# Both f16 halves of the turned rows made straight from PSUM, in a kernel of an adaLN block with linear attention

### What does this kernel compute?

```python
# per batch b of 2: x is 2048 x 256, 16 heads of 16, chunks of 64 tokens
mod = silu(c) @ wmod                           # sa, ca, ga, sb, cb, gb
h = layernorm(x) * (1 + ca) + sa
q, k, v, g = h @ Wq.T + bq, h @ Wk.T + bk, h @ Wv.T + bv, sigmoid(h @ Wg.T + bg)
q, k = elu(rope(q)) + 1, elu(rope(k)) + 1      # positions are tokens of the sequence
S, Z = 0, 0
for chunk in chunks:                           # per head
    S = S + k[chunk].T @ v[chunk];  Z = Z + k[chunk].sum(0)
    o[chunk] = g[chunk] * (q[chunk] @ S) / (q[chunk] @ Z + 1e-6)
x = x + ga * (o @ Wo.T + bo)                   # |ga|, |gb| at least 0.25
h = layernorm(x) * (1 + cb) + sb
wu, wg, wd = ternary(W_up), ternary(W_gate), ternary(W_down)   # clip(round(w / s), -1, 1) * s, s = mean(|w|) + 1e-8
x = x + gb * ((silu(h @ wu.T) * (h @ wg.T)) @ wd.T)
```

### What does the change do?

The f32 copy in SBUF goes. ScalarE writes the high half straight from the PSUM bank (`rows_high`), and VectorE makes the low half from the same bank and the high half in one instruction (`rows_low`), for all eight groups. So a turn bank comes free with the low half. GpSimd makes no low halves of these rows any more. The loads are put in another order (x tiles 1 to 3 earlier, the down weights last), six filler products move ahead of the first turn, and the lists of all engines are laid out anew. The diff is cut; what is left out is more of such moves in the lists.

```diff
-        n1_turned, h32_made, n1_hi_made, n1_lo_first, n1_lo_made = [
-            sem(n) for n in ("n1_turned", "h32_made", "n1_hi_made", "n1_lo_first", "n1_lo_made")]
+        n1_turned, n1_hi_made, n1_lo_made = [sem(n) for n in ("n1_turned", "n1_hi_made", "n1_lo_made")]
...
-        rows_split = lambda k: (n1_lo_made, k) if k else (n1_lo_first, 1)
+        rows_split = lambda k: (n1_lo_made, k + 1)
...
             load_x(ORDER[0])
+            load_x(ORDER[1])
             sp.dma_start(small[:], small_t).then_inc(s_small, 16)
-            load_x(ORDER[1])
+            load_x(ORDER[2])
+            load_x(ORDER[3])
             load_modulation(0)
-            load_x(ORDER[2])
             load_modulation(1)
-            load_x(ORDER[3])
             sp.dma_start(wa32[:, :, K], w_k.rearrange("p (c n) -> p c n", c=DC)).then_inc(s_wk, 16)
             sp.dma_start(wa32[:, :, V], w_v.rearrange("p (c n) -> p c n", c=DC)).then_inc(s_wv, 16)
+            load_x(ORDER[4])
             load_biases()
-            load_x(ORDER[4])
             load_x(ORDER[5])
             sp.dma_start(wa32[:, :, 2 * D:4 * D], w_qg.rearrange("p (c n) -> p c n", c=DC)).then_inc(s_wqg, 16)
-            load_x(ORDER[6])
+            sp.dma_start(wmod[:].rearrange("p c n -> p (c n)"), w_mod_b).then_inc(s_wmod_b, 16)
             load_rope(0)
-            sp.dma_start(wmod[:].rearrange("p c n -> p (c n)"), w_mod_b).then_inc(s_wmod_b, 16)
             load_x(ORDER[7])
             sp.dma_start(wf32[:, 0], w_up).then_inc(s_wf[0], 16)
+            load_x(ORDER[6])
             load_rope(1)
-            sp.dma_start(wf32[:, 2], w_down).then_inc(s_wf[2], 16)
             sp.dma_start(wmod_t2[:].rearrange("p c n -> p (c n)"), w_mod_t2).then_inc(s_wmod_t2, 16)
+            sp.dma_start(wo32[:].rearrange("p c n -> p (c n)"), w_out).then_inc(s_wo, 16)
             sp.dma_start(wf32[:, 1], w_gate).then_inc(s_wf[1], 16)
             sp.dma_start(mask[:].rearrange("p c n -> p (c n)"), mask_t).then_inc(s_mask, 16)
-            sp.dma_start(wo32[:].rearrange("p c n -> p (c n)"), w_out).then_inc(s_wo, 16)
             sp.dma_start(bo_rows[:], b_out.broadcast_to([P, D])).then_inc(s_wo, 16)
+            sp.dma_start(wf32[:, 2], w_down).then_inc(s_wf[2], 16)
...
-            def norm_low(k):
-
-                pool.wait_ge(n1_hi_made, k + 1)
-                nc.gpsimd.tensor_tensor(n1_lo[:, ORDER[k]], h32[:, k % 2], n1_hi[:, ORDER[k]], ALU.subtract).then_inc(n1_lo_made, 1)
...
             norm_factors(0)
             norm_factors(1)
             norm_factors(2)
-            norm_low(1)
             norm_factors(3)
-            norm_low(2)
             add_rope(0)
             add_rope(1)
-            norm_low(3)
-            norm_low(4)
             add_rope(2)
             add_rope(3)
             norm_factors(4)
-            norm_low(5)
             add_rope(4)
+            output_weights()
             add_rope(5)
-            norm_low(6)
-            norm_low(7)
+            bias_residual(0)
+            bias_residual(1)
             add_rope(6)
             add_rope(7)
-            bias_residual(0)
             add_state(0, 0)
             add_state(0, 1)
             add_state(0, 2)
             add_state(0, 3)
-            output_weights()
...
-            def copy_rows(k):
+            def rows_high(k):
 
                 act.wait_ge(n1_turned, k + 1)
-                if k >= 2:
-                    act.wait_ge(*rows_split(k - 2))
-                nc.scalar.activation(h32[:, k % 2], by_chunk(turn_bank["n", k]), ACT.Copy, scale=S_N).then_inc(h32_made, 1)
+                nc.scalar.activation(n1_hi[:, ORDER[k]], by_chunk(turn_bank["n", k]), ACT.Copy, scale=S_N).then_inc(n1_hi_made, 1)
...
+            normalise(0)
             condition()
-            normalise(0)
-            copy_rows(0)
             normalise(1)
+            rows_high(0)
+            rows_high(1)
+            normalise(2)
+            value_weights_high()
             key_weights_high()
-            value_weights_high()
-            copy_rows(1)
             bias_high(0)
-            normalise(2)
+            rows_high(2)
+            normalise(3)
             other_weights_high(0)
-            copy_rows(2)
             other_weights_high(1)
-            normalise(3)
+            rows_high(3)
             values(0)
-            scale_gates()
             normalise(4)
             normalise(5)
+            scale_gates()
+            values(1)
             exp(0)
-            copy_rows(3)
-            copy_rows(4)
+            exp(1)
             sign(0)
-            exp(1)
-            values(1)
             sum_abs(0)
+            values(2)
+            bias_high(1)
             sign(1)
-            bias_high(1)
-            values(2)
-            copy_rows(5)
             sum_abs(1)
+            values(6)
             exp(2)
             exp(3)
+            rows_high(4)
             gate_magnitudes()
-            values(6)
+            sign(2)
             normalise(6)
             normalise(7)
-            copy_rows(6)
-            sign(2)
-            sign(3)
             gate_tanh(0)
             exp(4)
-            copy_rows(7)
+            rows_high(5)
+            rows_high(6)
+            sign(3)
             exp(5)
+            rows_high(7)
...
-            def norm_high(k):
-
-                dve.wait_ge(h32_made, k + 1)
-                nc.vector.tensor_copy(n1_hi[:, ORDER[k]], h32[:, k % 2]).then_inc(n1_hi_made, 1)
-                if k == 0:
-                    dve.wait_ge(n1_hi_made, 1)
-                    nc.vector.tensor_tensor(n1_lo[:, ORDER[0]], h32[:, 0], n1_hi[:, ORDER[0]], ALU.subtract).then_inc(n1_lo_first, 1)
+            def rows_low(k):
+
+                dve.wait_ge(n1_hi_made, k + 1)
+                nc.vector.scalar_tensor_tensor(n1_lo[:, ORDER[k]], by_chunk(turn_bank["n", k]), S_N, n1_hi[:, ORDER[k]], ALU.mult,
+                                               ALU.subtract).then_inc(n1_lo_made, 1)
...
             tile_stats(0)
             mean_var(0)
-            spread_valid()
-            condition()
             tile_stats(1)
             mean_var(1)
+            condition()
+            tile_stats(2)
+            tile_stats(3)
+            mean_var(2)
+            scale_valid()
             modulation(0)
-            norm_high(0)
-            tile_stats(2)
             modulation(1)
-            tile_stats(3)
-            scale_valid()
-            mean_var(2)
-            key_weights_low()
+            rows_low(0)
+            rows_low(1)
             value_weights_low()
             add_bias(0)
+            key_weights_low()
+            bias_low(0)
             tile_stats(4)
-            bias_low(0)
-            norm_high(1)
             tile_stats(5)
+            spread_valid()
             mean_var(3)
-            norm_high(2)
             other_weights_low(0)
             other_weights_low(1)
             rotate(0)
+            rotate(1)
+            add_bias(1)
+            rows_low(2)
+            rows_low(3)
+            cut_above(0)
+            cut_above(1)
             gate_products()
-            rotate(1)
-            cut_above(0)
-            add_bias(1)
+            elu_one(0)
+            elu_one(1)
+            rotate(2)
+            rotate(3)
             tile_stats(6)
-            elu_one(0)
-            cut_above(1)
-            norm_high(3)
-            norm_high(4)
             tile_stats(7)
-            rotate(2)
-            elu_one(1)
-            rotate(3)
-            bias_low(1)
-            mean_var(4)
             cut_above(2)
             cut_above(3)
+            mean_var(4)
+            bias_low(1)
             second_modulation(0)
             elu_one(2)
-            norm_high(5)
             elu_one(3)
             rotate(4)
+            rows_low(4)
+            gate_signs()
+            cut_above(4)
             rotate(5)
-            norm_high(6)
+            output_bias()
+            rows_low(5)
             scales(0)
-            cut_above(4)
-            gate_signs()
             elu_one(4)
-            norm_high(7)
+            rows_low(6)
+            elu_one(5)
             rotate(6)
-            elu_one(5)
             rotate(7)
-            output_bias()
+            ternary(0)
+            rows_low(7)
...
             second_modulation(1)
+            normalise_second(0, 0)
+            normalise_second(0, 1)
             gate_num(1, 0)
             gate_num(1, 1)
             divide(1, 0)
             divide(1, 1)
-            normalise_second(0, 0)
-            normalise_second(0, 1)
             ternary(3)
...
                     kind, m = turns[n - 2]
-                    pe.wait_ge(*((h32_made, m + 1) if kind == "n" else (q_copied, m + 1)))
+                    pe.wait_ge(*((n1_lo_made, m + 1) if kind == "n" else (q_copied, m + 1)))
...
-                    pe.wait_ge(h32_made, GROUPS)
+                    pe.wait_ge(n1_lo_made, GROUPS)
...
-                    pe.wait_ge(h32_made, GROUPS)
```

(153 more changed lines are left out.)

### What did one profiled run look like?

One profiled execution on the slowest core, in us unless ns is written; L12 is line 12 of the kernel. 1 busy time (PEld: TensorE's weight loads), 2 busy tenths in 40 slices (PEclk: granted clock), 3 DMA queues, 4 the chain that ended last, 5 costly groups with the idle time before them and its releaser, 6 DMA issues.

```text
span 93.5 us, 2457 instructions; the slowest of 8 cores (92.7 to 93.5 us)
## 1 busy us (share of the span) xinstructions
PE 84.2 (90%) x938; PEld 72.9 (78%) x938; DVE 76.3 (82%) x195; ACT 61.2 (65%) x108; POOL 55.4 (59%) x64
## 2 busy tenths in 40 slices
PE   3308999899999999999999999999989999999960
PEld 3208996776888988888988897889968988888850
DVE  0195997999999999999879999999999775990560
ACT  5126284999899899999979847250764875964000
POOL 7233033599689859939898990685003148598420
PEclk9999999999999999999999999999999999999999
DMA  2979999999999300000000000000000000000033
GB/s 22 295 92 330 286 323 331 355 354 316 330 340 316 129 0 0 0 0 7 0 0 7 4 0 0 7 0 11 0 0 0 0 0 7 0 0 0 0 106 118
DMA packets 4419, 9.54 MB, mean 102 GB/s; under 512 B 436, under 2 KB 2100, under 8 KB 4024
## 3 DMA queue, kind: packets, MB, share of 16 engines
q1 hardware_dynamic: 4408, 9.40, 32.0%
HBM read 8.87 MB, written 0.52 MB: 101 GB/s over the span
## 4 chain that ended last, share of the span: by engine, by line
PE 81%; DVE 8%; DMA 4%; issue 2%; POOL 1%; ACT 1%; DVEq 0%
PE bank L1161 27%; PE bank L1330 8%; PE bank L1331 8%; PE bank L1130 7%; PE bank L1073 7%; PE bank L1174 5%; PE bank L1350 4%; PE bank L1348 4%; DMA x_sb<-in_x 4%; PE bank L1208 4%; PE bank L1105 2%; PE bank L1295 2%; DVE stats L687 2%; PE bank L1258 1%; PE bank L1229 1%
## 5 line engine op out<-in xcount | busy, mean ns | idle before, releaser
L356 POOL TENSOR_TENSOR turned<-turned 128x512 f32<-128x512 f32 x10 | 14.8, 1490 | 0.9 <-DVE turned L716 0.8
L1330 PE MATMUL bank<-n_hi,w 128*128 128x256 f16 x64 | 14.1, 272 | 0.3 <-DVE n_lo L922 0.3
L1331 PE MATMUL bank<-n_lo,w 128*128 128x256 f16 x64 | 14.1, 273 | 0.0
L362 POOL TENSOR_TENSOR n_lo<-o,n_hi 128x512 f16<-128x512 f32 x7 | 8.8, 1261 | 6.5 <-DVE n_hi L702 6.5
L1073 PE MATMUL bank<-mean_mat 128*128 128x128 f32 x66 | 11.2, 328 | 1.5 <-POOL mean_mat L332 1.5
L397 POOL TENSOR_TENSOR wa<-n 128x512 f16<-128x512 f32 x7 | 9.1, 1322 | 5.3 <-ACT n L588 5.3
L716 DVE TENSOR_TENSOR turned<-bank,rope 128x1024 f32<-128x1024 f32 x10 | 12.1, 1215 | 0.3
L1161 PE MATMUL bank<-wa_hi,n_hi 128*128 128x256 f16 x80 | 12.0, 273 | 0.0
L1161 PE MATMUL bank<-wa_hi,n_lo 128*128 128x256 f16 x80 | 12.0, 273 | 0.0
L1161 PE MATMUL bank<-wa_lo,n_hi 128*128 128x256 f16 x80 | 12.0, 273 | 0.0
L1073 PEld LDWEIGHTS bank<-mean_mat 128*128 128x128 f32 x66 | 10.3, 241 | 1.6 <-POOL mean_mat L332 1.5
(11 more groups left out here) (127 smaller groups left out, 199.3 us busy)
## 6 DMA issues: line engine op xcount, KB each, us to landing
x_sb<-in_x SPq DMA_DIRECT2D x8, 256.0 KB, 7.6
wf<-in_w_up SPq DMA_DIRECT2D x1, 1024.0 KB, 13.3
wf<-in_w_down SPq DMA_DIRECT2D x1, 1024.0 KB, 15.4
wf<-in_w_gate SPq DMA_DIRECT2D x1, 1024.0 KB, 18.6
wmod_t<-in_w_mod_a SPq DMA_DIRECT2D x2, 256.0 KB, 6.5
wa<-in_w_qg SPq DMA_DIRECT2D x1, 512.0 KB, 8.5
wmod<-in_w_mod_b SPq DMA_DIRECT2D x1, 512.0 KB, 9.2
wmod_t<-in_w_mod_t SPq DMA_DIRECT2D x1, 512.0 KB, 16.5
```

The costliest lines, as they stand in the source:

```text
L356: nc.gpsimd.tensor_tensor(pairs(rot[:, u % 2]), pairs(rot[:, u % 2]), pairs(neg[:, u % 2])[:, :, ::-1], ALU.add)\
L362: nc.gpsimd.tensor_tensor(n1_lo[:, ORDER[k]], h32[:, k % 2], n1_hi[:, ORDER[k]], ALU.subtract).then_inc(n1_lo_made, 1)
L1330: nc.tensor.matmul(dst[:, e], w[:, c, ee], h2_hi[:, i, c], start=c == 0, stop=False)
L1331: last = nc.tensor.matmul(dst[:, e], w[:, c, ee], h2_lo[:, i, c], start=False, stop=c == DC - 1)
```

### What were the times without the change?

| what | before |
|---|---|
| time, median of 3 runs | 95.96 us (95.33 to 96.57) |
| the profiled execution: time; span | 95.26 us; 93.5 us |
| TensorE matmul busy, share of the span | 84.2 us, 90% |
| VectorE | 76.3 us, 82% |
| ScalarE | 61.2 us, 65% |
| GpSimd | 55.4 us, 59% |
| DMA | 9.54 MB, busy in the first 34 us |

### What was expected?

The prediction took TensorE to bound the kernel from 7.3 us on. It summed 95.96 - 1.1 (head) + 0.3 (VectorE) - 0.2 (less queueing) = 95.0 us, with a range of 93.3 to 96.6 us.

### Did it help?

Run time went down by 0.64%.

| what | before | after |
|---|---|---|
| time, median of 20 runs each | 95.97 us | 95.21 us |
| ratio after to before, 95% interval | | 0.9936 (0.9914 to 0.9958) |
| span of the traced execution, slowest core | 93.5 us | 93.3 us |
| TensorE matmul busy | 84.2 us | 84.9 us |
| VectorE busy | 76.3 us | 75.6 us |

The change makes the kernel 0.6% faster. The ratio is no quotient of the two medians: it leaves out the executions in which the cores of a die were slower at a lower granted clock, and those more than 1.5% above the fastest. The traced executions are only 0.2 us apart (95.26 and 95.06 us): 95.26 us is the lowest of the 20 runs before.

What follows compares the result with a forecast made beforehand.

Steps and rivals of the forecast that it cites:

- TensorE bounds, and only filler and waits can be saved: Whole kernel: TensorE has almost no gap from 7.3 us on, its real work is unchanged, so only filler or waits can shrink.
- The head gains 1.1 us: Kernel start: the shift product, at 14.20 us before, starts near 13.0 us, set by the value weights; about 1.1 us gained.
- Six filler products less cost over 1.2 us less: Head: nine instead of fifteen fillers behind the first turn, at 2.99 to 3.19 us for seven, save over 1.2 us.
- VectorE has 1.4 us more to do: VectorE: eight two-operand PSUM reads at 685 ns replace eight casts and one subtraction, 5.5 us for 4.05, 1.4 us more.
- Of the 1.4 us, 0.3 us is lost: VectorE, busy in all of 50 to 60 us: some extra work is recovered, so 0.3 us of the head's 1.1 is lost.
- GpSimd was not what TensorE waited for: GpSimd loses seven subtractions, but TensorE was not waiting for it; no separate size given.
- The second normalisation ahead of the last gating helps VectorE: VectorE's order: this move, with earlier x tiles filling its early wait, gets back some of the 1.4 us.
- 0.2 us won by less queueing on GpSimd and ScalarE: GpSimd and ScalarE: less queueing was counted as a further gain of 0.2 us.
- The other side: turn banks that come free with the low half delay TensorE, 97.0 us: Rival: VectorE's 1.4 us extra delays both turns and the last group's gating, 97.0 us; no chance given for it alone.

### Why was the prediction right, and where it was not?

The forecast was 95.0 us and the measurement 95.21 us, 0.6% under the kernel before (ratio 0.9936), so result and direction hold. The main cause of the gain is the head: six more filler products run ahead of the first turn of rows, where TensorE was idle, and those behind it end earlier. With these fillers alone put back into the changed kernel the ratio is 0.9993 (0.9972 to 1.0014), so the gain is gone. What counts is not how many fillers stand behind the first turn: with five more of them put into the wait for the value weights there are 14, for 15 before, and the ratio is still 0.9951.

The head pays only in the new lists. In the kernel before, the fillers moved alone made the ratio 1.0102, the whole new head alone (fillers, loads and the first entries of the lists) 1.0044, and the new head with the halves 1.0075. The making of the halves straight from PSUM gives no gain by itself either: alone it costs 0.8% (1.0078), and with all of the change but the moved fillers the kernel is where it was (0.9993).

- *TensorE bounds, and only filler and waits can be saved.* Right for the kernel before. In the changed kernel it holds on two of the eight cores, one of them the slowest, which the trace shows. On the six others the chain of waits goes through VectorE up to the low half of the fifth group of rows, ready at 35.2 to 35.5 us, and TensorE waits about 0.28 us for it. An earlier start of TensorE beyond that gains nothing there.
- *The head gains 1.1 us.* This is the term that was mis-sized: it measured 0.4 us on the slowest core. The shift product did start earlier, by 0.8 us in the median of the cores and by 1.65 us on the traced one. By the second shift product, at equal work, 0.3 us (median) and 0.4 us (slowest core) were left. On the traced core and one more the clock fell to its lower level behind a gap of 2.4 and 2.1 us, and on the traced core shift product, turn and first products took 1.49, 1.05 and 2.06 us in the chain of waits, for 1.04, 0.44 and 1.31 us at the higher level, 1.8 us more. Of the six other cores two kept all of their earlier start, two lost 0.2 us, and two lost 0.6 and 1.1 us; on these two TensorE waits 0.3 us for the low half of the value weights. On all six it waits 0.4 to 0.5 us for the low half of the bias, which goes from the shift product through VectorE, ScalarE and VectorE; it did so before too, for 0.2 to 0.8 us.
- *Six filler products less cost over 1.2 us less.* Their price was read at the slow pace, 3.19 us for seven. With nine of them ahead of the first turn seven take 1.72 us on the traced core, so the shift product came to wait for the weights, not for fillers, on six of the eight cores. The granted clock is 1.00 in the records of both.
- *VectorE has 1.4 us more to do.* Right for the halves as such: eight times 682 ns is 5.46 us, for 4.05 us. With the halves alone VectorE was busy 1.1 us longer, 77.3 us for 76.2 us on core 0. But in the changed kernel its busy time is 75.6 us for 76.3 us on the slowest core, as operations that the change does not touch got shorter. On core 0 the last step of elu took 720 ns for 809 ns, the compare 441 ns for 533 ns, a variance 171 ns for 355 ns, the division 389 ns for 496 ns. I had not looked for that. With the halves alone, where GpSimd has lost its subtractions too, they took 764, 479, 352 and 528 ns; so about half of it for the first two, and nothing for the others, came with the work taken off GpSimd, and the rest with the new order of the lists. The Trainium skill, "SBUF — State Buffer", section "Who interferes with whom", has VectorE and GpSimd share a pair of SBUF ports, which one holds while the other stands still. The trace agrees where it is plainest: a VectorE operation of 0.40 us took 1.37 us beside a GpSimd addition of 1.29 us.
- *Of the 1.4 us, 0.3 us is lost.* With the halves alone it was 0.9 us: the middle of the kernel, from the second shift product to the first product of the second part, took 48.85 us on core 0 for 47.94 us. In the changed kernel it takes 47.57 us with one turn of 0.44 us fewer in it, 48.01 us at equal work, so 0.1 us more: the wait of 0.28 us for a low half is new, and the wait of 0.3 us at the first product of the second part is gone. The new lists took most of the loss away, by the shorter operations above and by an order in which the turns don't wait for their bank.
- *GpSimd was not what TensorE waited for.* Right for the kernel before. In the new lists it would be, at least with the subtractions at places that were not tuned: with copy, cast and subtractions put back TensorE waits 2.8 us for GpSimd's low halves and 3.1 us for the casts, and the kernel takes 104.6 us.
- *The second normalisation ahead of the last gating helps VectorE.* Not by itself: alone it made the ratio 1.0080, since it met a GpSimd addition that the changed kernel has moved away. There the wait of 0.3 us at the first product of the second part is gone.
- *0.2 us won by less queueing on GpSimd and ScalarE.* No run shows this term by itself.
- *The other side: turn banks that come free with the low half delay TensorE, 97.0 us.* The mechanism is real in the old lists, where the turn of two groups of rows took 1.29 us for 1.03 us and the kernel 96.2 us. In the new ones no turn waits 0.2 us or more for its bank; what is left is the projection's wait of 0.28 us for a low half.

The sum was 1.1 us less, 0.3 us more and 0.2 us less, 1.0 us in all. On the slowest core of the traces TensorE's last product comes 0.67 us earlier (89.65 for 90.32 us): 0.41 us from the head, 0.24 us by the start of the second part (68.06 for 68.71 us is 0.65), and 0.02 us in the second part. So the direction and the place were right, and the head was taken for nearly three times what it gives. Not all of the 0.67 us reaches the end. The span of the traced execution is only 0.2 us shorter, as the last stores take 2.7 us from issue to landing for 1.9 us; from VectorE's last operation to the end of the span it is 2.6 us for 2.3 us in the mean of the cores. Why the stores take longer was not tested.

What stays open: the gain depends on the chip. On one where cores 2, 3, 6 and 7 ran at a lower clock, the changed kernel's ratio was 1.0036 (1.0000 to 1.0073), with cores 2 and 3 lower in all of its executions and in 3 of 17 of the kernel before, while its four other cores were 0.25 us faster on average than before. And the share of the fillers, 0.6% by the ratios, is a difference of two ratios from different chips; by the mean span of the slowest core it is 0.2 us. How much each of the new orders contributes was not taken apart.

### What carries over to other kernels?

Follow an early start to the next place at which the engine must wait: here 0.8 us at the first product was 0.3 us a few projections later, and on most cores TensorE then waited for VectorE. A change of who makes what and a new order of the lists can each cost when put in alone and pay together (here the halves alone had a ratio of 1.0078, the new head alone 1.0044, the early second normalisation alone 1.0080, and the whole change 0.9936), so an ablation of one part speaks of that part in that order only. Taking work off GpSimd, and a new order of both lists, can shorten VectorE's operations; where the two engines meet decides it; so price a move between them by both engines' groups.

### What did the runs show of the hardware?

- Idle time of 1.3 to 2.4 us of TensorE soon after the start made its granted clock fall on some cores and not on others. Behind gaps of 2.1 and 2.4 us two cores were at 0.50, the lower level, in all of 14 to 16 us; behind gaps of 2.0 and 2.4 us two others stayed at 1.00; one was at 0.60 on average from 8 to 12 us, behind a gap of 1.3 us. With five fillers in the gap 0.6 cores per run fell for 2.8. The Trainium skill, "TensorE: Matmul & The Clock Gate", Part 1, names a lower level of 1.2 GHz, half of the full 2.4 GHz, for an array that was idle; the 0.50 from 14 to 16 us agrees.
- On one chip, the records of two cores have a granted clock of 0.81, between the two levels, in every 2 us from 26 to 40 us, with TensorE busy all of that time.
- On one core seven filler products took 3.19 us in the kernel before and 1.72 us in the changed one, at a granted clock of 1.00 in both records. What TensorE did before them differs: three fillers and a gap of 4.2 us in the one, nine fillers and a gap of 1.0 us in the other.
- The time of the kernel before differed by chip, from 95.4 to 96.7 us in the median, more than the change gives. A ratio near 1 is worth stating with its chip's own reference.
